# Stage 2 of a fused decoder layer: rounding magnitudes on ScalarE, x2 normalised on ScalarE, h scaled on GpSimd, scores in runs over four row groups, with a new order and new PSUM banks

## The diff under test

- **Rounding.** The constant is no longer made of the bits of the exponent. ScalarE takes the magnitude of the divided value times 2^22 (`magnitudes_of_x`, `magnitudes_of_h`), and VectorE's add and take-off take the larger of that and 1.5 times 2^22 in one three-operand instruction each. The take-off is reversed, so the rounded values change sign; the scales of `gate_tanh` and `add_down` undo it.
- **x2** is made by ScalarE from a shift made by GpSimd, as x1 already is. **h's scale** (`hq`) is made by GpSimd.
- **Nudges** are three-operand instructions with a constant tensor `tiny`.
- **Scores.** First scores and products go over all four groups in one run; the two shifts of pairs follow each other.
- **Order and banks.** Each engine's loop has a new order. h is one round later (`turn_hq(r - 7)`, `down(r - 8)`), `up(r - 6, 1)` stands at the start of the next round, there is one round more, and a table `BANK` gives the banks. Keys and values of the memory's tiles 8 to 15 are made in other rounds.

```diff
+        "gate0": 7, "up0": 6, "gate1": 5, "up1": 7, "q": 0, "down": 6, "ct": 5, "kv8": 7, "kv9": 3, "kv10": 4,
+        "kv11": 1, "kv12": 6, "kv13": 6, "kv14": 6, "kv15": 0}
 PIECES = 12
...
-            def first_scores(t, pair):
-                if tile(t):
-                    pe.wait_ge(s["k_low"], 10 if t < 10 else TILES)
-                    if pair:
-                        at_least(pe, "h_low", t - 3)
-                    else:
-                        at_least(pe, "h1", t - 2)
-                        pe.wait_ge(s["x1_low"], min(t + 2, TILES))
+            def first_scores(t):
+                if tile(t):
+                    pe.wait_ge(s["k_low"], max(t + 1, 11))
+                    at_least(pe, "h_low", t - 4)
+                    at_least(pe, "gated1", t - 2)
                     pe.wait_ge(s["q_b"], t + 1)
                     for idx in range(PER_BANK):
-                        for g in (2 * pair, 2 * pair + 1):
+                        for g in range(GROUPS):
                             q, k = head_at(a.q[:, t % 2], k_b[:, t], g, idx)
                             ins = pe.matmul(bank_group(g)[:, idx * P:(idx + 1) * P], q[:, 0, :], k[:, 0, :],
                                             start=(idx == 0), stop=True, skip_group_check=True)
-                    ins.then_inc(s["max_ps_b" + str(pair)], 1)
...
+            def tile_products(t):
+                if tile(t):
                     pe.wait_ge(s["q_low_b"], t + 1)
...
                     for idx in range(PER_BANK):
                         for n, (q_part, k_part) in enumerate(PARTS):
-                            for g in (2 * pair, 2 * pair + 1):
+                            for g in range(GROUPS):
                                 q, k = head_at(a.q[:, t % 2], k_b[:, t], g, idx)
                                 pe.matmul(bank_group(g)[:, idx * P:(idx + 1) * P], k[:, k_part, :], q[:, q_part, :],
                                           start=idx == 0 and n == 0, stop=False, skip_group_check=True)
...
-            for r in range(TILES + 7):
+            for r in range(TILES + 8):
                 turn_attention(r)
+                rest_of_hq(r - 8)
+                rest_of_queries(r - 3)
+                up(r - 6, 1)
+                first_scores(r - 3)
+                turn_context(r - 4)
+                turn_x1(r - 2)
...
+            def normalise_x2(t):
+                if tile(t):
+                    at_least(act, "sum_f", t - 3)
+                    act.wait_ge(s["shift_n"], t + 1)
+                    act.activation(x2[:, t % 4, :], nb.r[:, 0, :], ACT.Identity, bias=nb.shift[:, 0:1],
+                                   scale=nb.rstd[:, 0:1]).then_inc(s["x2"], 1)
+
+            def magnitudes_of_x(t):
+                if tile(t):
+                    act.wait_ge(s["x_divided"], t + 1)
+                    act.activation(xm_c[:, :], xn_c[:, :], ACT.Abs, scale=ROUND_UNIT).then_inc(s["x_magnitude"], 1)
+
+            def magnitudes_of_h(t):
+                if tile(t):
+                    act.wait_ge(s["h_divided"], t + 1)
+                    act.activation(hm[:, :], tg[:, :], ACT.Abs, scale=ROUND_UNIT).then_inc(s["h_magnitude"], 1)
...
             def second_norm(t):
                 if tile(t):
-                    rsqrt_var(nb, "n", nb.mv[:, 0, :], t).then_inc(s["rstd_n"], 1)
+                    at_least(pool, "x2", t)
+                    link(rsqrt_var(nb, "n", nb.mv[:, 0, :], t))
+                    shift_of_mean(nb, "n", nb.mv[:, 0, :])
...
+            def scale_h(t):
+                if tile(t):
+                    pool.wait_ge(s["rounded"], t + 1)
+                    at_least(pool, "ht_ps", t)
+                    pool.tensor_tensor(blocks(hq[:, 0:I]), blocks(tg[:, :]), spread(hs[:, t % 2, :]), ALU.mult)\
+                        .then_inc(s["hq"], 1)
...
+                def divide(self, t):
+                    if tile(t):
+                        ready(self.done)
+                        dve.tensor_tensor(blocks(self.norm), blocks(self.src(t)), spread(self.inverse), ALU.mult)\
+                           .then_inc(s[self.name + "_divided"], 1)
+
+                def add(self, t):
+                    if tile(t):
+                        dve.wait_ge(s[self.name + "_magnitude"], t + 1)
+                        self.done = mark(dve.scalar_tensor_tensor(self.norm, self.magnitude, ROUND_HALF, self.norm,
+                                                                  ALU.max, ALU.add))
+
+                def take_off(self, t):
                     ready(self.done)
...
-                def exponents(self):
-                    ready(self.done)
-                    self.done = mark(dve.tensor_scalar(self.magic.bitcast(U16), upper(self.norm), EXPONENT, None,
-                                                       ALU.bitwise_and))
-
-                def constants(self):
-                    ready(self.done)
-                    self.done = mark(dve.tensor_scalar(self.magic, self.magic, 1.0, ROUND_HALF, ALU.max, ALU.mult))
-
-                def add(self):
-                    ready(self.done)
-                    return dve.tensor_tensor(self.norm, self.norm, self.magic, ALU.add)
+                    return dve.scalar_tensor_tensor(self.norm, self.magnitude, ROUND_HALF, self.norm,
+                                                    ALU.max, ALU.subtract)
...
-            def normalise_x2(t):
-                if tile(t):
-                    dve.wait_ge(s["rstd_n"], t + 1)
-                    round_x.done = mark(dve.tensor_scalar(x2[:, t % 4, :], nb.r[:, 0, :], nb.mv[:, 0, 0:1],
-                                                          nb.rstd[:, 0:1], ALU.subtract, ALU.mult))
```

More of the change, by code:

```diff
@@ L659, in gate @@
                 if tile(t):
+                    if half == 0 and t >= TILES - 2:
+                        pe.wait_ge(s["h1"], t)
                     pe.wait_ge(s["xq_low"], t + 1)
@@ L936, in output @@
                                    scale=nf.rstd[:, 0:1]).then_inc(s["y"], 1)
-            for r in range(TILES + 8):
+            for r in range(TILES + 9):
                 copy_attention(r)
+                if r == 6:
+                    high_of_mem(15)
+                part_of_queries(r - 3, 1)
+                output(r - 9)
+                part_of_x1(r - 2, 0)
+                if r == 2:
+                    high_of_mem(11)
+                if r == 1:
+                    more_keys_values(8, at_bank("kv8"))
+                if r == 4:
+                    high_of_mem(14)
+                copy_context(r - 4)
@@ new lines, in _ @@
+                add_down(r - 8)
+                h_divide(r - 6)
+                norm_o.half_stats(r, r % 2)
+                norm_f.half_stats(r - 8)
+                times_gate(r - 5, 0)
+                norm_o.stats(r, r % 2)
+                x_maxima(r - 4)
+                round_x.nudge(r - 4)
+                norm_f.stats(r - 8)
+                round_x.reciprocal(r - 4)
+                round_x.divide(r - 4)
+                round_h.add(r - 6)
+                if r == 0:
+                    more_keys(8, at_bank("kv8"))
@@ L1414, in _ @@
+                add_context(r - 3)
                 if r == 2:
[L1415 to L1427 removed]
```

476 lines of the change are left out of this document (224 added, 252 removed).

## The computation

```python
# x: (128, 128, 256); context: (128, 128, 256); 16 heads of 16
x = layernorm(x + self_attention(x))       # biases, time bias, its output read back with mixed axes
x = layernorm(x + cross_attention(x, ctx))
x = layernorm(x + ffn(x))

def fp4_quant_dequant(x):                  # blocks of 16 along the last axis
    scale = maximum(max(abs(xb)) / 6.0, 1e-12)
    xn = xb / scale
    q = GRID[searchsorted(MID, abs(xn))] * sign(xn) * scale   # grid 0 .5 1 1.5 2 3 4 6
def ffn(x):
    gate, up = fp4(x) @ fp4(w_gate).T, fp4(x) @ fp4(w_up).T   # 704 wide
    return fp4(silu(gate) * up) @ fp4(w_down).T
```

## Baseline

| engine | busy us | share of the span | instructions |
|---|---|---|---|
| TensorE (PE) | 396.5 | 91% | 5716 |
| TensorE's weight loads (PEld, beside PE) | 292.1 | 67% | 5716 |
| VectorE (DVE) | 364.0 | 84% | 847 |
| ScalarE (ACT) | 286.6 | 66% | 563 |
| GpSimd (POOL) | 138.5 | 32% | 229 |

### Its profile

The page is one execution under the profiler, slowest core; times in us unless marked ns, Lnnn a source line. Parts: engine busy times, 40 slices in busy tenths (PEclk is TensorE's granted clock), DMA queues, the critical chain, the costliest instruction groups (busy, mean ns, idle before and its releaser), DMA issues.

```text
span 433.6 us, 13611 instructions; the slowest of 8 cores (429.8 to 433.6 us)
## 1 busy us (share of the span) xinstructions
PE 396.5 (91%) x5716; PEld 292.1 (67%) x5716; DVE 364.0 (84%) x847; ACT 286.6 (66%) x563; POOL 138.5 (32%) x229
## 2 busy tenths in 40 slices
PE   1699999999898989999999999999999999999564
PEld 1576767767676877767777777776777777677342
DVE  4589999999784334779999999999999999998981
ACT  2378887879888657776657667666766766665322
POOL 1124232242211345232435345353443623312101
PEclk9889999999999999999999999999999999999997
DMA  7961212112174221000000100110100000000000
GB/s 188 303 220 19 23 15 26 17 15 27 14 137 98 31 66 44 27 24 26 26 14 15 38 26 14 38 38 3 39 26 14 14 2 14 15 14 13 14 12 24
DMA packets 42301, 18.77 MB, mean 43 GB/s; under 512 B 34048, under 2 KB 40192, under 8 KB 42112
## 3 DMA queue, kind: packets, MB, share of 16 engines
q1 hardware_dynamic: 42240, 17.90, 17.2%
HBM read 13.70 MB, written 4.19 MB: 41 GB/s over the span
## 4 chain that ended last, share of the span: by engine, by line
PE 60%; DVE 24%; ACT 6%; DMA 5%; issue 3%; POOL 1%; SPq 0%; DVEq 0%; POOLq 0%; ACTq 0%
PE scores L96 29%; PE work L96 27%; DVE mx L120 7%; DMA wself<-w_self 3%; DVE q L117 3%; PE scores L99 2%; DMA wraw<-ctxt 2%; DVE wnorm L114 2%; ACT scores L102 2%; DVE wmagic L111 1%; PE work L99 1%; DVE ctx L114 1%; DVE v L117 1%; DVE wblock L120 1%; DVE k L117 1%
## 5 line engine op out<-in xcount | busy, mean ns | idle before, releaser
L102 ACT ACTIVATE e<-scores 128x1024 f32<-128x1024 f32 x48 | 47.8, 1044 | 23.6 <-PE scores L96 23.6
L120 DVE TENSOR_REDUCE mx<-scores 128x8 bf16<-128x1024 f32 x48 | 57.4, 1224 | 1.2 <-PE scores L96 1.1
L102 ACT ACTIVATE scores<-bias_kq 128x1024 f32<-128x1024 f32 x32 | 32.8, 1024 | 13.7 <-DVE mx L120 13.7
L96 PE MATMUL scores<-wdn,hqt 128*128 128x256 f16 x288 | 37.5, 278 | 0.0
L102 ACT ACTIVATE hqt<-work 128x768 f16<-128x768 f32 x32 | 25.9, 810 | 16.4 <-PE work L96 16.2
L96 PE MATMUL work<-wgu,xqt 128*128 128x352 f16 x192 | 35.2, 324 | 0.5 <-ACT xqt L102 0.5
L114 POOL TENSOR_TENSOR var_n<-mv_n,eps 128x1 f32<-128x1 f32 x16 | 11.6, 725 | 71.3 <-DVE mv_n L129 71.3
L96 PE MATMUL scores<-wgu,xqt 128*128 128x352 f16 x192 | 33.9, 315 | 0.0
L96 PEld LDWEIGHTS scores<-wdn,hqt 128*128 128x128 f16 x288 | 27.8, 100 | 6.7 <-issue 0.3
L114 POOL TENSOR_TENSOR wnorm<-wnorm,wmagic 128x384 f32<-128x384 f32 x12 | 11.0, 915 | 63.2 <-DVE wnorm L114 63.2
L96 PE MATMUL work<-xt_a,wself 128*128 128x128 f16 x384 | 31.1, 231 | 0.0
(11 more groups left out here) (178 smaller groups left out, 1114.9 us busy)
## 6 DMA issues: line engine op xcount, KB each, us to landing
wraw<-w_ffn SPq DMA_DIRECT2D x3, 768.0 KB, 15.8
xt_a<-xt SPq DMA_DIRECT2D x4, 512.0 KB, 16.3
x_o<-x SPq DMA_DIRECT2D x16, 128.0 KB, 2.0
ctx_dram<-ctx SPq DMA_DIRECT2D x16, 128.0 KB, 3.0
wraw<-ctxt SPq DMA_DIRECT2D x4, 512.0 KB, 9.2
att<-ctx_dram SPq DMA_DIRECT2D x16, 128.0 KB, 2.0
out<-y_sb SPq DMA_DIRECT2D x16, 128.0 KB, 1.7
wself<-w_self SPq DMA_DIRECT2D x2, 512.0 KB, 9.4
```

The lines of the kernel that those rows point to most:

```text
L96: return self.carry(self.engine.matmul(*a, **k))
L102: return self.carry(self.engine.activation(*a, **k))
L120: return self.carry(self.engine.tensor_reduce(*a, **k))
```

## Timing with the edit

Faster: a run takes 4.8% less time than it did.

The changed kernel takes **414.87 us** (median of four executions), the kernel before 435.05 beside it: a ratio of 0.9516, 95% interval 0.9473 to 0.9558. Three of the four took 412.78 to 415.5; the fourth took 433.39, with two cores at a lower granted clock (0.92), and counts in the median alone, not in the ratio. The forecast was 412.0, with 404 to 426 as its range. The profiled execution took 415.5 (span 414.0, slowest core 6); the one before had a span of 433.6, so 19.6 us of span are to be explained.

What follows compares the result with a forecast made beforehand. TensorE was taken to set the 15.43 us round, with VectorE 0.5 us behind. From 435.14 us, -24.0 (score work) + 4.6 (waits) + 2.0 (first rounds) - 4.7 (moved work) - 1.0 (drain) = -23.1 gave 412.0, range 404 to 426.

Steps and rivals of the forecast that it cites:

- Work on TensorE: Steady round: products, first scores and shifts fall from 2.73 to 1.23 us, all else unchanged, so 15.43 becomes 13.93.
- Waits: Steady round: TensorE waits 0.23 us before the turned x1 and 0.12 before the shifts, giving a round of 14.28.
- Other engines: Steady round: VectorE busy falls from 14.94 to 12.46 us, ScalarE rises to 11.9, GpSimd's h scale takes 1.4.
- First rounds: First rounds with scores: little covers the score chain, so saved work partly becomes idle: plus 2.0 us, bounds 0 and 5.
- the moved work: Before the last tile's turned context: h's added round of delay moves 4.7 us of TensorE work into the drain, hidden there.
- The drain: Last tile's turned context to the last output: 35.3 us becomes 34.3, minus 1.0, bounds 32 and 38.
- a sign of being wrong: End of the kernel: the prediction is wrong if the drain is longer than before.
- VectorE as the bound: Rival, steady round: GpSimd's scale takes 2.1 us, VectorE's nudge stands 0.7 longer, round 14.9, time 420; chance 0.17.
- The slower rival: Steady round: GpSimd's h scale takes 3.5 us and shifts VectorE's tail, round 16.2, time 437; chance 0.05.
- Runs of four carry over: Rival, TensorE's rounds: they do not carry over, round near 15.4, time 432; chance 0.07 shared with the table-load rival.
- no table is switched: Rival, ScalarE: two table loads of 1.28 us a round, round about 15.9, time 433; chance 0.07 shared with the 432 rival.
- No new waits: Rival, steady round: both TensorE waits are hidden by drift, round 13.93, time 407; chance 0.18.

Runs made afterwards that it cites:

- product-first run: Changed kernel with VectorE multiplying h's second half by its up product before dequantising x, instead of after: 416.32 us, ratio 0.9576.
- second run of the changed kernel: The changed kernel measured once more with no edit, beside later runs and the kernel before: 414.19 us, ratio 0.9540.
- keys first: Changed kernel with keys and values of memory tile 8 made at the start of stage 2, one round earlier: 412.47 us, ratio 0.9488.
- filler run: Changed kernel with nine unread products on TensorE ahead of tile 14's last down products: 412.20 us, ratio 0.9486.
- scale on VectorE: Changed kernel with h's scale moved from GpSimd back to VectorE, behind h's maximum: 416.96 us, ratio 0.9598.
- the last kernel: Changed kernel plus tile 8's keys earlier, nine unread products, six down products before turned x1, and ScalarE's context copy before x1's: 409.88 us, ratio 0.9436.

## Review

### Why the prediction was right, and where it missed

**Work on TensorE: forecast 13.93, measured 13.68** (14.10 less waits of 0.42). Two misses of opposite sign. The first scores take 0.33, not 0.23: I scaled by steps and left out the change back to full-array matmuls, some 0.10. But I also took everything else on TensorE as unchanged, and it is not. One of before's neighbours of the score runs, with the row that follows it:

```profile
260.04 1.48 PE L96 MATMUL scores<-wdn,hqt 128*128 128x256 f16 x12
261.44 0.40 PE L96 MATMUL work<-xt_a,q 32*128 32x128 f16 x8
```

Twelve down products in front of a score run took 1.40 (260.04 to 261.44), now 1.31 (282.39 to 283.70); the projected attention took 0.97 (269.91 to 270.88), now 0.87 (287.12 to 287.99). The low part of q (scores<-q,neg_ident), and gate and up together, give 0.09 each. That is 0.37 that the sum lacked. Where exactly the array loses 0.1 at such a border was not tried by itself. The products came as forecast, 0.69 for 0.68, and the shifts 0.32 for 0.32.

**Waits: forecast 0.23 + 0.12, measured 0.30 + 0.12**, both at the places named and put down to VectorE's hh and ScalarE's mt by their ends. The product-first run showed that the first is TensorE's own up matmul seen through VectorE, as the layout had it. What sets the round was not as I had it. I had TensorE's work and waits set it, with VectorE 0.1 under them. But taking away TensorE's wait ahead of the turned x1 left the round at 14.09 and 14.10, and 0.67 more work on VectorE made it 0.68 longer. A loop through VectorE and GpSimd's x_plus is as long as TensorE's work with its waits, and the prediction had not followed it.

**Other engines.** ScalarE 11.54 busy (11.9 forecast), hm 0.78 (0.75), xm_c 0.43 (0.4), x2 0.59 (0.60), hq 1.39 (1.4), one table load. VectorE 13.28, not 12.46: this term was undersized by 0.82. Of that 0.38 is the nudge beside hq (0.56 for 0.18) and 0.08 is tg; the rest is spread over smaller steps and was not traced. It still fitted, but without a margin.

**First rounds: plus 2.0 forecast, about 5.0 measured.** The first nine rounds are 7.6 shorter (82.75 for 90.37). The sum's other terms for them are six rounds with scores (-9.0), the moved work (-4.7, which falls into them, as h is one round later from its first tile on) and three rounds of the two waits (+1.05), together 12.65 less. So the term was 5.0, at the upper end of its bounds. Of this 1.7 is the clock: in the second run of the changed kernel, where the slowest core's clock stayed up, the nine rounds take 81.08, and 80.47 with the keys first. I had not counted the clock. The rest fits the mechanism that I named, idle time where little covers the score chain: from the fourth to the tenth turned attention TensorE is not busy for 3.0 us (70.66 less 67.67), before for 1.1 (80.03 less 78.91). No run takes that part by itself.

**The other rounds.** From the tenth turned attention to the sixteenth it is 84.51 (92.56 before), 8.05 less where 6.9 was forecast; from there to tile 15's turned context 53.99 (59.50 before), 5.5 less for 4.6. Stage 2 also starts 0.83 later. That makes the 20.35 for the forecast's 22.1. It was in part luck that the total came so near: 3.0 lost in the first rounds and 0.8 at the start of stage 2 stand against 2.0 gained in the others.

**The drain, minus 1.0 forecast.** This is the step that failed: 0.8 longer instead of 1.0 shorter, which the prediction itself had named as a sign of being wrong. A term is missing from the sum, that of the clock. TensorE, idle for 2.25 us in the drain, is granted the lower clock on the products that tile 15's h queues behind, and the filler run, which keeps the clock up, takes 2.33 off: 33.8 (374.63 to 408.39), near the 34.3 that the sum gave. This nearness is luck, as the 35.3 that I started from held time lost to the clock too:

```profile
398.01 1.95 PE L96 MATMUL work<-wgu,xqt 128*128 128x352 f16 x12
...
410.00 3.49 PE L96 MATMUL work<-wgu,xqt 128*128 128x352 f16 x12 [0.48 <-ACT xqt L102]
...
425.18 3.18 PE L96 MATMUL scores<-wdn,hqt 128*128 128x256 f16 x18
```

Twelve of tile 15's gate and up products took 3.49 where the same twelve of tile 14 took 1.95, and the last down products 3.18 for 2.13: 2.6 us, if all of it lay on the chain (an estimate). Without it before's stretch would be 32.7. So no run shows the chain itself 1.0 shorter, as the sum had it; by this estimate it became about 1 longer. Which of its hops was undersized stays open.

**The rivals.** VectorE as the bound (420) had its mechanism right in kind: hq on GpSimd does hold the nudge, by 0.37, not 0.7, and a loop through VectorE does close with the round, but at 14.10, not 14.9. The slower rival asked for 3.5 us for hq; it took 1.39. Runs of four carry over, and no table is switched. No new waits (407) asked for both waits to be hidden; the work is even less than it said, but both came.

### What to carry to other kernels

Read waits from differences of starts: an engine whose row says 14.02 of 14.11 busy stood 0.42 us waiting. A wait on an engine that is nearly full can be a second loop of the same length: three edits that took time from TensorE's waits moved the round by nothing or made it longer, until a loop through VectorE and GpSimd was found by what stayed constant (tg's end 0.75 behind x_plus) and by its parts, which add up to the round. And look at TensorE's idle times next to its critical work: 1.5 and 2.3 us of idleness cost as much again in clock (1.7 and 2.3 us on the slowest core), and two edits that compute nothing new, keys moved into the first gap and unread products in the second, gave 3.4 us where three changes of order gave 1.1 at most.

### What the runs showed of the hardware

**A lock between VectorE and GpSimd that goes to whoever comes first.** VectorE's tg, started just ahead of x_plus (289.69 and 289.72, scale on VectorE), took its 0.88 and x_plus 1.35; started 0.16 behind it (the last kernel) tg took 1.23 and x_plus 0.63. A nudge of 44 elements took 0.56, ending 0.06 behind hq, and 0.19 without it. The Trainium skill (SBUF — State Buffer, Who interferes with whom) says that the first to issue has the shared ports for its whole instruction and the other blocks; the rows agree, and they show what the forecast did not draw from it, that this ties the start of one engine's loop to the other's.

**Row groups.** Twelve steps of four 32-row matmuls take 0.69, twelve steps of two took 0.68: the third and fourth group are free. The Trainium skill (TensorE: Matmul & The Clock Gate, Packing small matmuls) says that such tiles overlap in the array but for about 4 ns each; by these rows it is less than that in long runs. TensorE's work fell by 15.43 - 13.68 = 1.75 a round; undoing the runs of four in the new order cost 0.60, some of it wait. The larger part thus came from score runs that follow each other instead of standing between full-array matmuls. Two of their neighbours are shorter by 0.09 and 0.10; what a border costs was not tried by itself.

**The clock.** Behind 2.25 us of idleness eighteen down products ran at a granted clock of 0.50 and took 4.04, against 2.13 at 1.00; behind 1.51 us, on seven of eight cores in one run and two of eight in another, 0.72 to 0.79 over the next 6 us. In that second run the slowest core had stood still for 1.5 us too and kept 1.00. I had priced idle time in the first rounds and in the drain at its own length, and had not expected that what follows it would differ from core to core and from run to run.
